# Gated product kept in its PSUM bank: four x3 banks and one attention bank in an audio tower kernel

## The diff under test

The SBUF buffer `hid` goes. VectorE writes the gated product back into the x3 bank that it read, ScalarE rounds from that bank, and VectorE subtracts from it. TensorE may write an x3 bank again once the low part is made, where before it was once the product was made. There are four x3 banks instead of three, and the bank `pb` goes: all steps of the attention and routing use `pa`. TensorE's `pe_v` waits for `sub`, its transposes of y wait for `combT`, and most steps from `pe_v` on move one pair later.

```diff
-        hid = sb("hid", [P, HID_SLOTS, GT])
-        x3_ps = ctx.enter_context(nc.psum_tensor("x3_ps", [P, 3, 512], F32))
+        x3_ps = ctx.enter_context(nc.psum_tensor("x3_ps", [P, X3_SLOTS, 512], F32))
-        pb = ctx.enter_context(nc.psum_tensor("pb", [P, 512], F32))
...
-                nc.scalar.activation(hid_hi[:, k, :], hid[:, k, :], ACT.Copy).then_inc(s_hi, 1)
+                nc.scalar.activation(hid_hi[:, k, :], x3_ps[:, X3_SLOT[q], 0:GT], ACT.Copy).then_inc(s_hi, 1)
...
-                after(dve, s_lo, last_use(HID_SLOT, g, q))
-                nc.vector.tensor_tensor(hid[:, HID_SLOT[q], :], x3_ps[:, X3_SLOT[q], 0:GT], factor,
-                                        ALU.mult).then_inc(s_h, 1)
+                hid = x3_ps[:, X3_SLOT[q], 0:GT]
+                nc.vector.tensor_tensor(hid, hid, factor, ALU.mult).then_inc(s_h, 1)
...
-                nc.vector.tensor_tensor(hid_lo[:, k, :], hid[:, k, :], hid_hi[:, k, :].bitcast(F32),
+                nc.vector.tensor_tensor(hid_lo[:, k, :], x3_ps[:, X3_SLOT[q], 0:GT], hid_hi[:, k, :].bitcast(F32),
                                         ALU.subtract).then_inc(s_lo, 1)
...
                 if name == "pe_v":
+                    pe.wait_ge(s_dv, base + DV["sub"])
                     group(g, pa3, lambda p: (xnT[:, p, :], wv_sb[:]))
...
             def x3_hi(g, q):
-                after(pe, s_h, last_use(X3_SLOT, g, q))
+                after(pe, s_lo, last_use(X3_SLOT, g, q))
...
                     if q == HEAD - 2 and prev:
-                        pe.wait_ge(s_ac, g * 8 + AC["score"])
+                        pe.wait_ge(s_ac, g * 8 + AC["combT"])
                         y_transpose(g - 1)
...
-X3_SLOT = [q % 3 for q in range(NQ - 1)] + [1]
+X3_SLOTS = 4
+X3_SLOT = [q % X3_SLOTS for q in range(NQ - 6)] + [0, 1, 2, 0, 1, 2]
...
-       "pe_score": 13, "pe_v": 14, "sub": 13, "exp": 15, "v": 15, "pe_out": 17, "h2": 17, "var2": 18,
-       "rstd2": 19, "xn2": 20, "pe_x2T": 22, "x2T": 22, "pe_gate": 23, "score": 23, "top": 23, "gsub": 24,
-       "taken": 25, "gexp": 26, "comb": 26, "pe_combT": 29, "combT": 29}
+       "pe_score": 13, "pe_v": 15, "sub": 13, "exp": 15, "v": 16, "pe_out": 18, "h2": 18, "var2": 19,
+       "rstd2": 20, "xn2": 21, "pe_x2T": 23, "x2T": 23, "pe_gate": 24, "score": 24, "top": 24, "gsub": 25,
+       "taken": 26, "gexp": 27, "comb": 27, "pe_combT": 29, "combT": 29}
```

More of the change, by code:

```diff
@@ L528, in act_step @@
                     act.wait_ge(s_pe, g * 8 + 2)
-                    nc.scalar.activation(pT[:].rearrange("p a b -> p (a b)"), pb[:], ACT.Copy).then_inc(s_ac, 1)
+                    nc.scalar.activation(pT[:].rearrange("p a b -> p (a b)"), pa[:], ACT.Copy).then_inc(s_ac, 1)
                 if name == "exp":
@@ L549, in act_step @@
                     after(act, s_comb, 32 * g)
-                    nc.scalar.activation(combT[:].rearrange("p a t -> p (a t)"), pb[:, 0:GT // 2], ACT.Copy).then_inc(s_ac, 1)
+                    nc.scalar.activation(combT[:].rearrange("p a t -> p (a t)"), pa[:, 0:GT // 2], ACT.Copy).then_inc(s_ac, 1)
             def y_copy(g):
@@ L778, in dve_step @@
                         r = slice(b * TP, (b + 1) * TP)
-                        sc = pb[r, :].rearrange("p (a q) -> p a q", a=PT)[:, :, b * TP:b * TP + T]
+                        sc = pa[r, :].rearrange("p (a q) -> p a q", a=PT)[:, :, b * TP:b * TP + T]
                         nc.vector.tensor_reduce(mx[r, :], sc, AX_X, ALU.max).then_inc(s_dv, 1)
@@ L802, in dve_step @@
                     after(dve, s_kept, g)
-                    nc.vector.tensor_tensor(h2[:], pb[:].rearrange("p (a o) -> p a o", a=PT), h_tok[:],
+                    nc.vector.tensor_tensor(h2[:], pa[:].rearrange("p (a o) -> p a o", a=PT), h_tok[:],
                                             ALU.add).then_inc(s_dv, 1)
@@ L988, in _ @@
             pa3 = pa[:].rearrange("p (a q) -> p a q", a=PT)
-            pb3 = pb[:].rearrange("p (a q) -> p a q", a=PT)
             def pe_step(g, name):
@@ L999, in pe_step @@
                     after(pe, s_ac, g * 8)
-                    nc.tensor.matmul(pb[:], qk_sb[:], xnT[:].rearrange("p a b -> p (a b)"), start=True,
+                    nc.tensor.matmul(pa[:], qk_sb[:], xnT[:].rearrange("p a b -> p (a b)"), start=True,
                                      stop=True).then_inc(s_pe, 1)
@@ L1003, in pe_step @@
                     pe.wait_ge(s_ac, g * 8 + AC["pT"])
-                    group(g, pb3, lambda p: (xnT[:, p, :], pT[:, p, :]))
+                    group(g, pa3, lambda p: (xnT[:, p, :], pT[:, p, :]))
                 if name == "pe_v":
+                    pe.wait_ge(s_dv, base + DV["sub"])
                     group(g, pa3, lambda p: (xnT[:, p, :], wv_sb[:]))
@@ L1008, in pe_step @@
                     pe.wait_ge(s_dv, base + DV["v"])
-                    group(g, pb3, lambda p: (att[:, p, :], v_sb[:, p, :]))
+                    group(g, pa3, lambda p: (att[:, p, :], v_sb[:, p, :]))
                 if name == "pe_x2T":
@@ L1021, in pe_step @@
                     for a in range(PT // 2):
-                        mm = nc.tensor.transpose(pb[:, a * TT:(a + 1) * TT],
+                        mm = nc.tensor.transpose(pa[:, a * TT:(a + 1) * TT],
                                                  comb[0:TT, 2 * a:2 * a + 2].rearrange("p a e -> p (a e)"),
```

## What the kernel has to compute

```python
h = tok_ref(x, W, b)                                  # signature scan, then @ W.T + b
h = h + attn_ref(layernorm(h), Wq, Wk, Wv)            # softmax over the queries' axis
xf = layernorm(h)
scores = xf @ w_gate.T                                # 64 experts
top_vals, top_idx = top_k(scores, 6)
comb = scatter(softmax(top_vals))                     # weights, zero for experts not taken
y = einsum('tei,eid->ted', silu(xf @ w1) * (xf @ w3), w2)
routed = einsum('ted,te->td', y, comb)
shared = silu(xf @ w_sg.T) * (xf @ w_su.T) @ w_sd.T
h = h + routed + shared
```

## Where the time went without the edit

| | before |
|---|---|
| time, median of 3 runs | 1896.92 us |
| lowest and highest | 1895.05 us, 1903.93 us |
| span of the profiled execution | 1907.4 us |
| mean granted TensorE clock | 0.983 |
| TensorE matmul busy | 1715.3 us, 90% |
| VectorE busy | 1647.8 us, 86% |
| GpSimd busy | 1045.2 us, 55% |
| ScalarE busy | 846.3 us, 44% |

### Its profile

How to read it: one execution, slowest core, us unless ns; L and a number is a source line. 1 busy time by engine, 2 the same in 40 slices (tenths; PEclk the granted TensorE clock), 3 DMA queues, 4 the chain that set the end, 5 groups by cost and what they waited for, 6 DMA issues and landing times.

```text
span 1907.4 us, 30770 instructions
## 1 busy us (share of the span) xinstructions
PE 1715.3 (90%) x7808; PEld 1379.4 (72%) x7808; DVE 1647.8 (86%) x2986; ACT 846.3 (44%) x1475; POOL 1045.2 (55%) x1104
## 2 busy tenths in 40 slices
PE   5888888888858999999999999999999999999998
PEld 4777777776646777777777777777777777777777
DVE  7888888899946888898898889888888988989898
ACT  2111111111014555555565555656555555655554
POOL 6666666655504555555555555555555555565555
PEclk9999999999978999999999999999999999999999
DMA  3000000000005444544544454455444545444454
GB/s 87 26 26 24 26 26 26 26 17 7 9 15 112 107 102 98 116 105 103 114 105 103 97 119 102 106 116 116 98 103 106 116 92 116 113 101 111 96 117 89
DMA packets 104236, 157.10 MB, mean 82 GB/s; under 512 B 11060, under 2 KB 101428, under 8 KB 104216
## 3 DMA queue, kind: packets, MB, share of 16 engines
q1 hardware_dynamic: 104216, 156.87, 35.5%
HBM read 146.49 MB, written 10.32 MB: 82 GB/s over the span
## 4 chain that ended last, share of the span: by engine, by line
PE 41%; DVE 29%; issue 18%; ACT 5%; POOL 3%; DVEq 1%; DMA 1%; ACTq 0%; POOLq 0%; SPq 0%
DVE h_sb L704 6%; PE x_ps L1046 5%; DVE e L666 4%; PE x_ps L1036 4%; PE x_ps L1037 4%; PE y_ps L1078 4%; PE x_ps L1050 4%; PE x_ps L1042 4%; PE x_ps L1043 4%; PE y_ps L1075 3%; PE y_ps L1076 3%; DVE hid L859 3%; POOL scaled L453 3%; DVE hid_lo L865 2%; ACT hid_hi L582 2%
## 5 line engine op out<-in xcount | busy, mean ns | idle before, releaser
L453 POOL TENSOR_TENSOR scaled<-sig,cbb 128x504 f32<-128x504 f32 x512 | 685.8, 1351 | 555.7 <-ACT sig L576 432.3
L865 DVE TENSOR_TENSOR hid_lo<-hid,hid_hi 128x504 fp32r<-128x504 f32 x544 | 592.9, 1090 | 103.4 <-ACT hid_hi L582 94.4
L576 ACT ACTIVATE sig<-x_ps 128x504 f32<-128x504 f32 x544 | 322.0, 592 | 392.0 <-PE x_ps L1046 290.0
L859 DVE TENSOR_TENSOR hid<-x_ps,scaled 128x504 f32<-128x504 f32 x512 | 343.9, 672 | 48.9 <-POOL scaled L453 48.4
L582 ACT ACTIVATE hid_hi<-hid 128x504 fp32r<-128x504 f32 x544 | 336.7, 619 | 48.5 <-DVE hid L859 44.5
L487 ACT ACTIVATE at_hi<-ta_ps 128x512 fp32r<-128x512 f32 x63 | 37.7, 599 | 438.2 <-PE t_ps L920 438.2
L1036 PE MATMUL x_ps<-x_hi,w_hi 128*128 128x504 f32 x544 | 231.9, 426 | 0.0
L1078 PE MATMUL y_ps<-hid_lo,w_hi 128*128 128x504 f32 x544 | 217.3, 399 | 14.3 <-DVE hid_lo L865 14.3
L1042 PE MATMUL x_ps<-x_hi,w_hi 128*128 128x504 f32 x544 | 215.3, 396 | 7.4 <-DVE hid L859 7.4
L1046 PE MATMUL x_ps<-x_lo,w_hi 128*128 128x504 f32 x544 | 214.2, 394 | 3.3 <-DVE x_lo L846 3.3
L1043 PE MATMUL x_ps<-x_hi,w_lo 128*128 128x504 f32 x544 | 214.6, 395 | 0.0
(11 more groups left out here) (123 smaller groups left out, 2583.9 us busy)
## 6 DMA issues: line engine op xcount, KB each, us to landing
cbb<-routing_weights SPq DMA_DIRECT2D x256, 504.0 KB, 6.2
chunk<-ffw SPq DMA_DIRECT2D x16, 408.0 KB, 3.2
h_tokens<-h_sb SPq DMA_DIRECT2D x63, 64.0 KB, 1.5
h_tok<-h_tokens SPq DMA_DIRECT2D x32, 126.0 KB
out<-y_sb SPq DMA_DIRECT2D x32, 126.0 KB
ws_raw<-wt SPq DMA_DIRECT2D x4, 512.0 KB, 4.8
routing_weights<-combT SPq DMA_DIRECT2D x32, 63.0 KB, 2.1
ws_raw<-wt SPq DMA_DIRECT2D x3, 256.0 KB
```

The costliest lines, as they stand in the source:

```text
L453: nc.gpsimd.tensor_tensor(scaled[:, q % 2, :], sig[:, q % 2, :], cbb[:, k % 2, (q - 2) % BATCH, :], ALU.mult).then_inc(s_sc, 1)
L576: nc.scalar.activation(sig[:, q % 2, :], x1_ps[:, q % 2, 0:GT], ACT.Silu).then_inc(s_silu, 1)
L859: nc.vector.tensor_tensor(hid[:, HID_SLOT[q], :], x3_ps[:, X3_SLOT[q], 0:GT], factor, ALU.mult).then_inc(s_h, 1)
L865: nc.vector.tensor_tensor(hid_lo[:, k, :], hid[:, k, :], hid_hi[:, k, :].bitcast(F32), ALU.subtract).then_inc(s_lo, 1)
```

## On the chip

Faster: a run takes 2.6% less time than it did.

The changed kernel took 1846.71 us (median of 4 runs, 1846.27 to 1847.81) against 1896.18 us before on the same chip (median of 4 runs, one more than in the table above): 49.5 us less, a ratio of 0.9743 (95% interval 0.9717 to 0.977). The profiled execution took 1846.27 us with a span of 1844.5 us and a mean granted TensorE clock of 0.990, where the one of before had 1907.4 us and 0.983.

What follows compares the result with a forecast made beforehand. From 620 us on TensorE was taken to bound the expert stage, its long gaps being waits for a lagging VectorE. Terms: 35 + 10 - 6 = 39 us less, so 1858 us, range 1838 to 1887 us.

Steps and rivals of the forecast that it cites:

- The low part at 672 ns: VectorE's subtraction per pair: 672 ns instead of 1090 with one operand in PSUM, 227 us of VectorE time over 544 pairs.
- 35 us less in TensorE's waits for the normalised rows: Expert stage from 620 us: about 1.2 us off each of 29 waits of 2.1 us, as three low parts shorten.
- About 10 us less of the 14.0 us: Expert stage: of TensorE's 15 waits for a low part, 14.0 us in all, about 10 us go.
- 6 us more for the routing weights: Weights' chain ends at pair 27 instead of 26, transposes stay at pair 29; slack used up, 0.4 us a group.
- Nothing for the x3 bank that is held until the low part is made: An x3 bank comes free one VectorE operation later; four banks were said to cover this, with no cost in the sum.
- strongest way to slower: VectorE lags after the weights' chain; TensorE waits about 2 us for an x3 bank three times per group: 90 us, 1948 us.

## Looking back

### Why the prediction was right in its range, and where its steps missed

The forecast was 1858 us with a range of 1838 to 1887 us; measured were 1846.71 us. The main cause is this: the low part, the VectorE subtraction of each pair, is held up by GpSimd's product of the same time when both of its operands lie in SBUF, and isn't when one lies in PSUM. With the operand moved it fell from 1090 to 677 ns, VectorE no longer ran late, and the 62.7 us that TensorE had waited for the normalised rows went whole. The prediction had named the operand's place and the lag of VectorE; that GpSimd's product makes the difference came out of the experiments.

With the product put back in SBUF and all else of the change kept, the low part took 1065 ns and the kernel 1945.98 us, 99 us more than the changed one. With TensorE also free to take the bank early, so that only the four banks, the shared attention bank and the later steps were left of the change, the kernel took 1893.59 us against 1904.54 us of the kernel before on that chip; that is 11 us of gain, against 49.5 us for the whole change. With GpSimd's product cut to 16 columns and the operands left in SBUF the low part took 679 ns. In the trace of the kernel before, all 326 low parts of over 0.75 us began while GpSimd's product ran, and of the 123 that no GpSimd instruction overlapped none took over 0.69 us. The stretch is seen in single instructions of the kernel before (timeline: start, duration, instruction):

```profile
1098.81 1.29 POOL L453 TENSOR_TENSOR scaled<-sig,cbb 128x504 f32<-128x504 f32 x1 [0.96 <-ACT sig L576]
1099.10 1.54 DVE L865 TENSOR_TENSOR hid_lo<-hid,hid_hi 128x504 fp32r<-128x504 f32 x1
...
1102.95 0.65 DVE L865 TENSOR_TENSOR hid_lo<-hid,hid_hi 128x504 fp32r<-128x504 f32 x1
...
1103.11 0.55 POOL L442 TENSOR_TENSOR vare<-mv,eps 128x4 f32<-128x4 f32 x1 [1.07 <-DVE mv L759]
```

The first low part began while GpSimd's product ran and ended 0.54 us after it (1100.64 against 1100.10 us), somewhat less than the 0.65 us that it takes alone. The second met an idle GpSimd and took 0.65 us; there GpSimd's tiny sum began meanwhile, and ended at 1103.66 us, just behind it (1103.60 us). The Trainium skill ("SBUF — State Buffer", section "SBUF: two separate sides") states that VectorE, with two SBUF inputs against a GpSimd operation that reads SBUF, or in a two-port mode, and GpSimd lock one shared pair of ports, and that the later one is fully blocked until the first is done. By that rule, the trace agrees in both directions: the four-column sum that took 0.55 us here took 0.20 us after the change, and still 0.55 us with GpSimd's product cut to 16 columns and both operands of the low part in SBUF.

The total came out closer than its terms, and that is luck: from 620 us on the forecast took 45 us of waits away and added 6 us, where from 600 us on 80.3 us went (62.7 + 14.3 + 3.3) and 30.7 us came (20.8 + 9.9). Gains and costs were both too small by 25 to 35 us. The steps of the forecast, one by one:

- The low part at 672 ns, as long as the product that had one operand in PSUM: right, 677 ns, and the 227 us less of VectorE time were 225 us (592.9 to 368.1).
- 35 us less in TensorE's waits for the normalised rows, from three faster low parts ahead of the statistics: mis-sized. All 61.6 us went. I counted only the low parts close ahead of the statistics, and gave the rest of each wait to GpSimd. These rows of the kernel before and then of the one after follow the second normalisation from the attention's last product:

```profile
1124.60 1.10 PE L980 MATMUL pb<-v_sb,att 128*128 128x128 f32 x8
...
1128.67 0.68 DVE L803 TENSOR_TENSOR h<-pb,h_tok 128x512 f32<-128x512 f32 x1
...
1136.50 2.42 DVE L752 TENSOR_SCALAR xn<-h,mv,rstd 128x128 f32<-128x128 f32 x4
```

```profile
1018.70 1.16 PE L977 MATMUL pa<-v_sb,att 128*128 128x128 f32 x8 [0.66 <-DVE v_sb L796]
...
1020.92 0.68 DVE L801 TENSOR_TENSOR h<-pa,h_tok 128x512 f32<-128x512 f32 x1
...
1027.81 1.82 DVE L750 TENSOR_SCALAR xn<-h,mv,rstd 128x128 f32<-128x128 f32 x4
```

  From the product's start to VectorE's addition 4.07 us became 2.22 us: the lag that VectorE had gathered earlier, which I had left out. From there to the end of the normalisation 10.25 us became 8.71 us. Together 3.4 us, more than the 2.89 us that TensorE had waited for these rows at 1138.97 us; it now waits for nothing there.
- About 10 us less of the 14.0 us that the third matmul of y had waited for a low part: all went.
- 6 us more for the routing weights, whose chain ends one pair later: nothing. Their last product, whose operands lie in SBUF too, took 0.42 us in each group where it had taken 1.56 us; with GpSimd's product cut to 16 columns it took 0.42 us in the old steps too. With the low part slow the price was real: 16.0 us of waits with the banks and later steps alone.
- Nothing for the x3 bank that is held until the low part is made, since four banks would cover it: wrong. Banks come round after four pairs, but after three for six pairs around the change of group, and there TensorE waits twice per group (timeline after):

```profile
1126.05 0.49 PE L1039 MATMUL x_ps<-x_hi,w_hi 128*128 128x504 f32 x1 [0.34 <-DVE hid_lo L862]
...
1135.03 0.68 DVE L862 TENSOR_TENSOR hid_lo<-x_ps,hid_hi 128x504 fp32r<-128x504 f32 x1 [1.36 <-ACT hid_hi L580]
...
1135.77 0.49 PE L1039 MATMUL x_ps<-x_hi,w_hi 128*128 128x504 f32 x1 [1.05 <-DVE hid_lo L862]
1136.10 0.39 PE L1040 MATMUL x_ps<-x_hi,w_lo 128*128 128x504 f32 x1
```

  It cost 20.8 us; the forecast had named this wait only as its strongest way to slower, at 90 us. Beside the one shared attention bank, which I had not priced, stand 9.9 us of waits for the scaled attention values, in the steps moved one pair later; which of the two makes them is not shown.
- The clock wasn't in the sum at all. In the profiled run of before six half-clock stretches cost 11.9 us, five of them 1.7 us each; five of the six stood behind gaps of 2.88 to 2.90 us, and one behind a gap of 1.83 us. The changed kernel has no gap over 1.1 us in its pairs' loop, and no such stretch.

The fourth bank is not a detail of the change: with three x3 banks, two attention banks and the old steps, and the product kept in place, the low part was as fast (678 ns) and the kernel took 2051.86 us, 147 us more than before. Three of its waits per group, of about 2 us each, stand where a bank comes round after two pairs (twice) or three. Neither half gives the gain by itself: in place alone +147 us, and banks and steps alone -11 us, both against 1904.54 us; both together -49.5 us against 1896.18 us. The banks make room in time for the low part, and the fast low part keeps that room short.

### What to carry to other kernels

Look at the spread of an operation's duration before its mean: the VectorE subtraction that took between 0.65 and 1.85 us for one shape was waiting for GpSimd, and leaving one operand in PSUM, where the data already was, took it out of the way with the same work. Before holding a PSUM bank longer, count after how many pairs it comes round at every position, the seam between groups included, since the kernel with three banks and the old steps lost 147 us where the whole change gained 49.5 us. When an engine that runs behind is made faster, the waits for it can vanish whole, not by the share of the operations between two marks, since the lag from before them goes too: 61.6 us went here where 35 us had been counted.

### What the runs showed of the hardware that was not expected

- An operation with one tensor input is stretched as well: the normalisation, a tensor-scalar operation from SBUF to SBUF, took 332 to 1334 ns for the same 128x128 from 600 us on in the trace before, and its four in a row fell from 2.42 to 1.82 us with the change. With GpSimd's product cut to 16 columns it took 336 to 347 ns each time, so it was that product that held it.
- VectorE read and wrote the same PSUM bank in one product at 686 ns, against 672 ns when it wrote to SBUF, while TensorE wrote other banks at its full 228 ns per matmul.
- TensorE's granted clock fell to its half level behind five of the ten gaps of 2.88 to 2.90 us and not behind the other five, and it fell behind one gap of 1.83 us too. In the kernel with three banks, whose waits last 2.2 us at most, it fell 17 times.
